# Late groups of a routed feed-forward kernel: down projection in three passes of rounded parts, gating of loaded rows on ScalarE

### What does this kernel compute?

```python
x = x + spikes(x, cond)                                  # cumulative sums, floors, differences
shared = silu(xf @ w1) * (xf @ w3) @ w2                  # 256 -> 512 -> 256, every token
s = sigmoid(concat([xf, tf], axis=-1) @ router_W)
_, topk_idx = top_k(s + router_bias, 2)
gates = s_sel / (denom + 1e-09)                          # s of the two chosen experts, normalised
h = gelu(einsum('nc,ech->enh', xf, W1e))
y = einsum('enh,ehc->enc', h, W2e)
routed = einsum('ne,enc->nc', combine, y)
x = x + (shared + routed) / 3
```

### What does the change do?

In the late groups the down product (all but the very last) is made of three passes like the up product. For this ScalarE makes a rounded copy of w_down once and of the hidden values of each block, VectorE takes the rest of w_down, and GpSimd the rest of the hidden values. The gating moves to ScalarE, which multiplies the loaded rows in place, and VectorE adds them in two passes of 512 columns for a unit; the units keep their order and get new places in the groups. The Silu waits for the gate half of an up product alone. The first up product of groups 5, 6 and 7 is issued ahead of the last down product of the group before.

```diff
+
+        wd_hi, wd_lo = [parts[:, 2 * n:2 * n + 2, :].rearrange("p n s -> p (n s)") for n in (0, 1)]
+        hid_hi, hid_lo = parts[:, 4:6, :], parts[:, 6:8, :]
 
         UNIT_AT = (0, 1, 2, 3, 4, 5, 6, 7, 8, 9, 10, 11, 14, 15, 12, 13)
         CONSTS, GATE_STEPS = 21, 12
+        UNITS_AT = {(NS, 2): (0,), (NS, 3): (1,), (NS + 1, 0): (2,), (NS + 1, 1): (3, 4), (NS + 1, 2): (5,),
+                    (NS + 1, 3): (6,), (NS + 2, 0): (7,), (NS + 2, 1): (8, 9), (NS + 2, 2): (10,),
+                    (NS + 2, 3): (11,), (NS + 3, 0): (12,), (NS + 3, 1): (13,), (NS + 3, 2): (14,),
+                    (NS + 3, 3): (15,)}
...
@@ -497,6 +510,11 @@
                 scatter_y(s)
             for k in range(NCHUNK):
                 pool.wait_ge(s_wlo[k], 16)
+            for g in range(NS, NG):
+                for b in range(SB - (g == NG - 1)):
+                    pool.wait_ge(s_hhi, (g - NS) * SB + b + 1)
+                    nc.gpsimd.tensor_tensor(hid_lo[:, b % 2, :], hid_of(g, b), hid_hi[:, b % 2, :].bitcast(F32),
+                                            ALU.subtract).then_inc(s_hlo, 1)
 
...
 
             def silu(g, b):
-                act_e.wait_ge(s_up, g * SB + b + 1)
+                act_e.wait_ge(s_gup, g * SB + b + 1)
                 after(act_e, s_hid, g * SB + b - 1)
                 nc.scalar.activation(act[:, b % 2, :], ps[2 * (b % 2)][:, :], ACT.Silu).then_inc(s_act, 1)
 
@@ -650,8 +668,33 @@
                         beside(g, 2 * b)
                     if g < NS:
                         beside(g, 2 * b + 1)
-                    elif b == SB - 1 and g + 1 < NG:
-                        split(g + 1)
+                    else:
+                        if b == SB - 1 and g + 1 < NG:
+                            split(g + 1)
+                        if (g, b) != (NG - 1, SB - 1):
+                            hid_rounded(g, b)
+                        for n in UNITS_AT.get((g, b), ()):
+                            gate_y(n)
+
+            def gate_y(n):
+
+                u = UNIT_AT[n]
+                act_e.wait_ge(s_gate, GATE_STEPS)
+                act_e.wait_ge(s_yv[n % YR], 16 * (n // YR + 1))
+                for k in range(2):
+                    for t in range(2):
+                        row = yv[n % YR][:, 2 * t + k, :]
+                        nc.scalar.activation(row, row, ACT.Copy, scale=gate[:, k, 2 * u + t:2 * u + t + 1]
+                                             ).then_inc(s_ygate, 1)
+
+            def hid_rounded(g, b):
+
+                act_e.wait_ge(s_hid, g * SB + b + 1)
+                if g == NS and b < 2:
+                    act_e.wait_ge(s_edn, STEPS)
+                else:
+                    act_e.wait_ge(s_down, g * SB + b - 1)
+                nc.scalar.activation(hid_hi[:, b % 2, :], hid_of(g, b), ACT.Copy).then_inc(s_hhi, 1)
 
             def experts_beside(s):
 
@@ -697,6 +740,10 @@
                         if s - 3 == SB:
                             act_e.wait_ge(s_x1, NG)
                         nc.scalar.activation(y_sb[(s - 3) % YB], ps[3][:, :], ACT.Copy).then_inc(s_ey, 1)
+                    if s == STEPS:
+                        act_e.wait_ge(s_eup, STEPS)
+                        act_e.wait_ge(s_wdown, 16)
+                        nc.scalar.activation(wd_hi, w_down[:, :], ACT.Copy).then_inc(s_wdhi, 1)
                     if s == STEPS + 2:
                         silu(NS, 0)
                     experts_beside(s)
@@ -1017,22 +1064,17 @@
             def unit(n):
 
                 u = UNIT_AT[n]
-                par, seen, at = n % YR, n // YR + 1, home_of(u // 2) + 2 * (u % 2)
+                par, at = n % YR, home_of(u // 2) + 2 * (u % 2)
                 if u // 2 < NG - 1:
                     dve.wait_ge(s_base, 2 * (u // 2 + 1))
                 else:
                     dve.wait_ge(s_scat[u // 4], 16 * 2 * RT)
-                dve.wait_ge(s_gate, GATE_STEPS)
-                dve.wait_ge(s_yv[par], 16 * seen)
-                for k in range(2):
-                    if k == 1:
-                        dve.wait_ge(s_cmid, n + 1)
-                    for t in range(2):
-                        tile = base[:, at + t, 0:C]
-                        last = nc.vector.scalar_tensor_tensor(tile, yv[par][:, 2 * t + k, :],
-                                                              gate[:, k, 2 * u + t:2 * u + t + 1], tile,
-                                                              ALU.mult, ALU.add)
-                    last.then_inc(s_cmid if k == 0 else s_comb, 1)
+                dve.wait_ge(s_ygate, 4 * (n + 1))
+                tile = base[:, at:at + 2, 0:C]
+                chosen_y = yv[par].rearrange("p (t k) c -> p t k c", t=2)
+                nc.vector.tensor_tensor(tile, chosen_y[:, :, 0, :], tile, ALU.add).then_inc(s_cmid, 1)
+                dve.wait_ge(s_cmid, n + 1)
+                nc.vector.tensor_tensor(tile, chosen_y[:, :, 1, :], tile, ALU.add).then_inc(s_comb, 1)
 
             def stream():
 
@@ -1103,6 +1145,7 @@
 
                 for b in range(SB):
                     dve.wait_ge(s_act, g * SB + b + 1)
+                    dve.wait_ge(s_up, g * SB + b + 1)
                     after(dve, s_down, g * SB + b + 1 - SB)
                     if g == NS and b < 2:
                         dve.wait_ge(s_yst[8 + b], 32 * len(range(8 + b, STEPS, YB)))
@@ -1120,11 +1163,9 @@
 
             def fill_late(g, at):
 
-                n = {(4, 3): 0, (4, 4): 1, (4, 5): 2, (4, 7): 3, (5, 1): 4, (5, 3): 5, (5, 4): 6, (5, 5): 7,
-                     (5, 7): 8, (6, 1): 9, (6, 3): 10, (6, 5): 11, (6, 7): 12, (7, 1): 13, (7, 3): 14,
-                     (7, 5): 15}.get((g, at))
-                if n is not None:
-                    unit(n)
+                if at % 2 == 1:
+                    for n in UNITS_AT.get((g, at // 2), ()):
+                        unit(n)
 
             def experts():
                 for s in range(STEPS + 2):
@@ -1180,6 +1221,8 @@
             experts()
             for _ in aside:
                 pass
+            dve.wait_ge(s_wdhi, 1)
+            nc.vector.tensor_tensor(wd_lo, w_down[:, :], wd_hi.bitcast(F32), ALU.subtract).then_inc(s_wdlo, 1)
             for g in range(NS, NG):
                 if g > NS:
                     finish(g - 1)
@@ -1208,18 +1251,26 @@
                         wh, wl = w_hi[:, col:col + P], w_lo[:, col:col + P]
                         last = three(ps[2 * (b % 2) + half][:, :], wh, wl, x_hi[:, c, :], x_lo[:, c, :],
                                      c == 0, c == CC - 1)
-                if 1 in halves:
-                    last.then_inc(s_up, 1)
+                    last.then_inc(s_gup if half == 0 else s_up, 1)
 
             def down(g, b):
 
                 pe.wait_ge(s_hid, g * SB + b + 1)
                 if b == 0:
                     after(pe, s_base, 2 * g)
+                rounded = g >= NS and (g, b) != (NG - 1, SB - 1)
+                if rounded:
+                    pe.wait_ge(s_hlo, (g - NS) * SB + b + 1)
+                    pe.wait_ge(s_wdlo, 1)
                 for t in range(TT):
-                    last = nc.tensor.matmul(ps_d[t // 2][:, (t % 2) * C:(t % 2 + 1) * C], hid_of(g, b)[:, t * P:(t + 1) * P],
-                                            w_down[:, b * C:(b + 1) * C], start=b == 0 and t % 2 == 0,
-                                            stop=b == SB - 1, skip_group_check=True)
+                    dst = ps_d[t // 2][:, (t % 2) * C:(t % 2 + 1) * C]
+                    first, toks, cols = b == 0 and t % 2 == 0, slice(t * P, (t + 1) * P), slice(b * C, (b + 1) * C)
+                    if not rounded:
+                        last = nc.tensor.matmul(dst, hid[:, b, toks], w_down[:, cols], start=first,
+                                                stop=b == SB - 1, skip_group_check=True)
+                    else:
+                        last = three(dst, hid_hi[:, b % 2, toks], hid_lo[:, b % 2, toks], wd_hi[:, cols],
+                                     wd_lo[:, cols], first, b == SB - 1)
                 last.then_inc(s_down, 1)
 
             def sums_taken(g):
@@ -1276,7 +1327,7 @@
                     pe.wait_ge(s_part, 2)
                     pe.wait_ge(s_wpneg, 1)
                     pe.wait_ge(s_wplo, 16)
-                if g != NS:
+                if g < NS:
                     up(g, 0)
                 if g == 0:
                     w_ready(0)
@@ -1319,6 +1370,9 @@
                     to_rows(2, 0)
                 elif g == 2:
                     logits(4)
+                if NS <= g < NG - 1:
+                    pe.wait_ge(s_xlo, g + 2)
+                    up(g + 1, 0)
                 down(g, 3)
                 if g == 0:
                     to_rows(1, 1)
```

More of the change, by code:

```diff
@@ L214, in build_spiking_moe @@
         s_up = sem("up_done")
+        s_gup = sem("gate_half_up_done")
         s_act = sem("silu_made")
         s_hid = sem("hidden_made")
+        s_hhi = sem("hidden_hi_made")
+        s_hlo = sem("hidden_lo_made")
```

(3 more changed lines are left out.)

### What does the profiler show before the change?

One profiled execution on the slowest core, in us unless ns is written; L12 is line 12 of the kernel. 1 busy time (PEld: TensorE's weight loads), 2 busy tenths in 40 slices (PEclk: granted clock), 3 DMA queues, 4 the chain that ended last, 5 costly groups with the idle time before them and its releaser, 6 DMA issues.

```text
span 337.5 us, 6995 instructions
## 1 busy us (share of the span) xinstructions
PE 312.4 (93%) x2012; PEld 282.9 (84%) x2012; DVE 218.0 (65%) x508; ACT 170.3 (50%) x287; POOL 158.3 (47%) x180
## 2 busy tenths in 40 slices
PE   0499999999999879979999999999999999999995
PEld 0388988777888879979999999999998878888884
DVE  4887769858997899478834344544441197866662
ACT  5757493567465665666565555655653411212020
POOL 3401014778787117777777777777756300000000
PEclk9997999989999999999999999999999999999999
DMA  6799375373979323536566775556322379857011
GB/s 219 145 352 195 93 186 142 109 221 101 256 206 295 102 72 116 174 127 202 160 189 192 220 236 159 157 190 188 127 79 83 132 224 395 281 182 218 2 62 62
DMA packets 36066, 57.79 MB, mean 171 GB/s; under 512 B 7232, under 2 KB 22592, under 8 KB 36032
## 3 DMA queue, kind: packets, MB, share of 16 engines
q1 hardware_dynamic: 26768, 30.02, 30.0%
q0 software_dynamic: 9264, 27.34, 26.9%
HBM read 33.14 MB, written 24.20 MB: 170 GB/s over the span
## 4 chain that ended last, share of the span: by engine, by line
PE 63%; DVE 14%; issue 7%; SPq 6%; ACT 5%; DMA 4%; POOLq 0%; DVEq 0%; ACTq 0%; POOL 0%
PE ps L1193 14%; PE ps L1195 13%; PE ps L1194 13%; PE ps_d L1220 12%; PE ps_r L1237 4%; SPq L296 2%; PE ps_d L1357 2%; DVE works L1111 1%; PE ps L1401 1%; PE ps_d L1401 1%; PE ps_t L1248 1%; PE ps L1357 1%; DMA xg<-y_rows 1%; SPq L297 1%; SPq L315 1%
## 5 line engine op out<-in xcount | busy, mean ns | idle before, releaser
L1193 PE MATMUL ps<-w_hi,parts 128*128 x288 | 87.1, 302 | 2.6 <-DVE parts L1134 1.4
L425 POOL DMA_INDIRECT x_slots<-base,slot_i x64 | 70.5, 1101 | 39.3 <-issue 22.8
L1195 PE MATMUL ps<-w_lo,parts 128*128 x288 | 81.1, 282 | 0.0
L1194 PE MATMUL ps<-w_hi,parts 128*128 x288 | 81.0, 281 | 0.0
L1193 PEld LDWEIGHTS ps<-w_hi,parts 128*128 128x128 f32 x288 | 54.3, 189 | 3.7 <-issue 3.6
L1220 PE MATMUL ps_d<-w_down,works 128*128 128x256 f32 x240 | 55.7, 380 | 0.3 <-DVE works L1111 0.3
L1193 PE MATMUL ps<-x_hi,w_hi 128*128 128x512 f32 x128 | 55.0, 429 | 0.8 <-DVE x_lo L998 0.8
L563 ACT ACTIVATE works<-ps 128x512 f32<-128x512 f32 x32 | 19.1, 596 | 70.9 <-PE ps L1195 69.1
L1194 PEld LDWEIGHTS ps<-w_hi,parts 128*128 128x128 f32 x288 | 54.4, 189 | 0.0
L1195 PEld LDWEIGHTS ps<-w_lo,parts 128*128 128x128 f32 x288 | 54.3, 189 | 0.0
L1194 PE MATMUL ps<-x_hi,w_lo 128*128 128x512 f32 x128 | 52.5, 410 | 0.0
(11 more groups left out here) (135 smaller groups left out, 497.6 us busy)
## 6 DMA issues: line engine op xcount, KB each, us to landing
xg<-x_slots SPq DMA_DIRECT2D x72, 129.0 KB
w_lo<-w_all POOLq DMA_DIRECT2D x9, 512.0 KB, 6.4
front<-y_rows SPq DMA_DIRECT2D x9, 512.0 KB, 5.4
x<-x_t SPq DMA_DIRECT2D x16, 256.0 KB, 5.2
xg<-w_all POOLq DMA_DIRECT2D x8, 512.0 KB, 8.3
out<-base SPq DMA_DIRECT2D x16, 256.0 KB, 2.8
xg<-y_rows SPq DMA_DIRECT2D x7, 512.0 KB, 4.7
x_slots<-zeros SPq DMA_DIRECT2D x1, 1024.0 KB, 8.2
```

Of the source, the lines that this page charges most:

```text
L425: nc.gpsimd.indirect_dma_start(x_slots, bass.IndirectOffsetOnAxis(ap=slot_i[:, k, r * RT + t:r * RT + t + 1], axis=0), base[:, rows_at(g) ...
L1193: nc.tensor.matmul(out, x_hi, w_hi, start=start, stop=False, skip_group_check=True)
L1194: nc.tensor.matmul(out, x_lo, w_hi, start=False, stop=False, skip_group_check=True)
L1195: return nc.tensor.matmul(out, x_hi, w_lo, start=False, stop=stop, skip_group_check=True)
```

### How long did it take before?

| | |
|---|---|
| time, median of 3 runs | 339.25 us (338.36 to 339.47) |
| the profiled execution | 339.23 us, its span 337.5 us |
| TensorE busy | 312.4 us (93%) |
| VectorE busy | 218.0 us (65%) |
| ScalarE busy | 170.3 us (50%) |
| GpSimd busy | 158.3 us (47%) |
| granted TensorE clock, mean of the span | 0.988 |

### What was expected?

A new loop between ScalarE and VectorE was to replace TensorE as the bound: 7.2 us lost in two five-unit groups, less about 1.2 for the first and 1 for overlap, about 5 us slower: 344.2 us, range 338.5 to 349.5.

### Did it help?

Slower: a run takes 3.5% more time than it did.

The changed kernel takes 351.12 us (median of 10 runs, 347.34 to 354.33); the kernel before takes 338.52 us in the runs beside them (334.94 to 339.93). The ratio is 1.0352, with a 95% interval of 1.0294 to 1.0410: slower, in the forecast direction, but the time lies beyond the range of 338.5 to 349.5 us.

The account below looks back on a forecast made before the run.

Parts of the forecast that it names:

- TensorE is the bound of the late groups: Four late groups before the change: TensorE's chain runs without a gap, one group repeating every 18.06 us.
- twelve rounded passes make a down product of 1.43 us instead of 1.73: Late groups' down products: 0.30 us saved 15 times, 4.5 us if nothing else binds.
- the 1.2 forecast: First late group: four cheaper down products give back about 1.2 us.
- a ring of ScalarE and VectorE: Late groups: multiplication, rounding, gating, additions, next multiplication wait in turn, 3.9 to 4.7 us, becoming the bound instead of TensorE.
- Its slots: Late groups: 4.2 us with one unit, gating 1.2 to 2.0 of it; 5.8 us where two units share one.
- the size of the end of a group: From a five-unit group's last multiplication: 0.69, low part of x 1.22, up product 2.79, down product 1.43, finish 1.38 us.
- The 1 us taken off for overlap: Late groups: a deduction of 1 us from the summed loss, for overlapping work.
- the last group is about even: Last late group, which moves no up product ahead: estimated to cost about as much as before.
- The end of the kernel: After the last group's finish: the prediction's sum has no term for it.
- a way to the other side: Late groups: gating and additions overlap the up products better, TensorE stays the bound, 4.5 us gained, 334.8 us; faster 0.16.

### Why the direction was right and the size wrong

The main cause of the slower time is the order of work on ScalarE in the late groups (the last four groups of 512 tokens, of four blocks each; a unit is the loaded expert rows of 256 tokens). The changed kernel gates a unit only after it has rounded the block's hidden values; the rounding waits for VectorE's multiplication, and VectorE's next multiplication stands behind the additions of the gated rows. That ring sets the pace: 4.38 us for a block with one unit and 5.99 with two, where TensorE needs 4.22. With nothing changed but the gating put ahead of the rounding, the kernel took 337.58 us (0.9955 of before, 0.9928 to 0.9983) instead of 351.12 us (1.0352), and a group with five units 17.82 us instead of 23.94. Taking another member out of the ring has the same effect: with the rounding taken out and plain down products the kernel took 337.30 us, and with the gating back on VectorE 339.62 us. The amount of added work is not the cause: all of it is still there in the kernel that only gates earlier. A second, smaller part is TensorE's clock, which fell after the idle time that the ring left: 1.6 us in each of the two groups with five units.

Point by point, as the prediction put it:

- That TensorE is the bound of the late groups held for the kernel before: it was busy for all of the 18.06 us of a group.
- That twelve rounded passes make a down product of 1.43 us instead of 1.73 held on TensorE at its full clock (twelve passes from 298.83 to 300.25 us). It shortens the first late group, where TensorE stays busy throughout (22.75 of 22.75 us), by 0.93 us of the 1.2 forecast. In the groups with five units TensorE is no longer the bound, so there it counts only for the down product at the group's end.
- That a ring of ScalarE and VectorE becomes the bound was right. Its slots (a block of a late group with the units placed in it) were put at 4.2 and 5.8 us and measured 4.38 and 5.99: 0.55 us too little for the three slots of a group. The parts come out as measured: 0.68 + 0.63 + 1.69 + 0.69 + 0.69 = 4.38 us, so it was the gating that was taken too low.
- The step that failed most is the size of the end of a group. The up product that was moved ahead was put at its usual 2.79 us, at the full clock, although the prediction's own ring left TensorE idle. It ran 4.51 us: TensorE had sat idle for 3.2 us ahead of the group's third down product, and after it the granted clock fell to 0.50, the 1.2 GHz level. With TensorE kept busy by otherwise useless matmuls the clock stayed at 1.00 and a group took 22.34 us instead of 23.94: 1.6 us for each of two groups. With the up product put back behind the down product the kernel took 351.50 us: then it was the down product that ran at the lower clock. A group came to 23.94 us where the prediction had 21.7. (Two groups at 21.7 instead of 18.06 us are 7.3 us and not 7.2; that slip is of no weight.)
- The 1 us taken off for overlap had no ground: the slots run as long as the sum of their parts.
- That the last group is about even failed too. From its first multiplication to its finish (VectorE's addition of the down product to the output rows) it took 341.50 - 325.58 = 15.92 us, before 333.37 - 318.73 = 14.64. It runs in the same ring: three slots of 4.38 us to its last multiplication, 13.15 us, where the kernel before took 10.09. What follows that multiplication is shorter, 2.77 us instead of 4.55, because one down product is left there, where most of three stood before; the additions of the last unit end 0.6 us ahead of the finish and cost nothing.
- The end of the kernel was put at nothing. From the start of the last finish to the end the changed kernel takes 0.97 us more, 5.10 instead of 4.13. The stores are not it: their traffic ends 3.3 us after that start in both. At the very end SyncE waits for TensorE's sequencer, 1.1 us instead of 0.2. The wait is 0.2 us again with plain down products, and 1.1 to 1.4 us in every kernel run here with the three-pass product. What the sequencer does in that time is not shown.

Together, in the profiles from the first late up product on: 2 x 5.87 us for the groups with five units, 1.28 for the last, 0.97 from its finish on, less 0.93 for the first, come to 13.05 us, against a forecast of about 5.

The prediction named a way to the other side: gating and additions hidden behind a TensorE that stays the bound, and 4.5 us gained. The order of instructions in the changed kernel prevented it. With the gating ahead of the rounding the gain comes in part: 0.45%, about 1.5 us. There a group with five units takes 17.82 us where TensorE's work of four blocks at 4.22 us would take 16.88; by its timeline VectorE's and GpSimd's passes hold each other up ahead of the third down product, which was not tested apart. The wait at the end is 1.4 us there instead of 0.2.

### What carries over to other kernels?

When work is moved from a full engine to an idle one, write down the order in which the two then wait for each other, once round; if the ring is longer than what the bounding engine needs for one step, the ring is the new bound, whatever the busy shares say. Put the work that waits for nobody (here the gating of loaded rows) ahead of the work that waits for the other engine: on ScalarE that swap alone took a group from 23.94 to 17.82 us. And where your own sum leaves TensorE idle, price what it does next at both of its clock levels as well: here, after 3.2 us without work, an up product took 4.51 us instead of 2.79.

### What did the runs show of the hardware?

In these traces a pass of VectorE with two operands in SBUF does not run beside GpSimd's subtraction of 128x512. It took 1.49 us instead of 0.48 for 256 columns, and 1.68 instead of 0.69 for an addition of 512, each from a start within GpSimd's pass of 1.30 or 1.36 us and to 0.3 or 0.6 us after its end. Where an addition came first, GpSimd's pass was the longer one: with the gating ahead of the rounding it took 1.75 us instead of 1.3 from 283.38 us, 0.11 us after the start of an addition that kept its 0.69 us. VectorE's multiplication, which reads one operand from PSUM, kept its 0.68 us beside it (at 283.88 us). In the changed kernel itself the additions fall after GpSimd's pass and take 0.69 us, so this is no part of its loss; it lengthens the kernels with another order. That GpSimd's pass is the cause is read from the coinciding times, and from the kernel with plain down products, which has the same additions and gatings but no pass on GpSimd: there VectorE is busy for 11.7 us of a group, and 13.8 us with the gating ahead of the rounding, where additions and GpSimd's passes meet. A kernel with the three-pass product and its low part on another engine was not run.

The Trainium skill, page "SBUF — State Buffer", section "SBUF: two separate sides", says of the pair of ports that VectorE and GpSimd share, "The shared pair is an **exclusive lock**, not a bandwidth split", and that VectorE takes it also for an instruction with two SBUF inputs, against a GpSimd instruction that reads SBUF; whoever starts first keeps it for the whole instruction. The traces here agree: the VectorE pass at 281.28 us, which started 0.08 us after GpSimd's, took 1.49 us instead of 0.48, the GpSimd pass that started 0.11 us after an addition took 1.75 us instead of 1.3, and the multiplications with a PSUM operand were not longer.

TensorE's granted clock was 0.50 from 292.40 to 294.30 us and 0.52 to 298.00, after an idle stretch of 3.2 us that ended at 290.86; its passes were back at their usual distance from about 297.9 on, though it had worked since 290.86 with one break of 0.7 us. In the last group it was idle for 1.6 us, up to 337.14, and its passes then started 0.12 us apart, at a granted clock of 1.00.
